# Mixture-of-experts results scattered to token order in the experts stage, with a plain load in the last stage and bf16 place products

## The edit

Every token row in the lists becomes 264 floats wide instead of 192. It holds the 192 features, a second copy of the last 64 of them, and the number of its output row: the token's number for the first choice, and 8192 more for the second. The padding rows point to a scrap area. In `run_experts` one load brings what two brought; VectorE takes the row numbers out of a tile a step before the tile begins; GpSimd scatters each result tile by them, with four indirect transfers of 128 rows, in place of SyncE's store. `combine` then computes no places, and SyncE loads the two results of an image with two plain transfers. In `route` the places come from two bf16 products of 32 columns in place of eight fp32 products of 8 columns, and ScalarE stages the wider rows with four instructions for one. The waits for GpSimd's transfers get the number of transfers as an argument.

```diff
 def route(...):
-        eye, ones = sb("eye4", [P, P], F32), sb("ones4", [P, P], F32)
+        eye, ones, earlier = sb("eye4", [P, P], F32), sb("ones4", [P, P], BF16), sb("earlier4", [P, P], BF16)
-        x_stage = two("x_stage", [P, TB, DIM], F32)
+        x_stage = two("x_stage", [P, TOP, TB, ROW], F32)        # ROW = 2 * P + 8
...
-                                                 x_stage[a][:, c % TB, :], None).then_inc(soft_rows_out[a], 16)
+                                                 x_stage[a][:, c // TB, c % TB, :], None).then_inc(soft_rows_out[a], 16)
...
-                for b in range(TB):
-                    out = rank_ps[:, b * EXPERTS:(b + 1) * EXPERTS]
-                    nc.tensor.matmul(out, small["earlier"][:, :], mask[:, b, :], start=True, stop=False)
-                    last = nc.tensor.matmul(out, ones[:, :], seen[:, b, :], start=False, stop=True)
-                last.then_inc(rank_up, 1)
+                out = rank_ps[:, 0:TB * EXPERTS]
+                nc.tensor.matmul(out, earlier[:, :], mask[:, :, :].rearrange("p b e -> p (b e)"), start=True, stop=False)
+                nc.tensor.matmul(out, ones[:, :], seen[:, 0:TB, :].rearrange("p b e -> p (b e)"), start=False,
+                                 stop=True).then_inc(rank_up, 1)
...
-                nc.scalar.activation(x_stage[a][:, :, :], x_all[:, bass.ds(j * TB, TB), :], ACT.Copy).then_inc(staged_x, 1)
+                for choice in range(TOP):
+                    nc.scalar.activation(x_stage[a][:, choice, :, 0:DIM], x_all[:, bass.ds(j * TB, TB), :], ACT.Copy)
+                    last = nc.scalar.activation(x_stage[a][:, choice, :, DIM:2 * P], x_all[:, bass.ds(j * TB, TB), P:DIM], ACT.Copy)
+                last.then_inc(staged_x, 1)
...
-                nc.vector.tensor_copy(keep["pick_all"][:, bass.ds(j, 1), :].rearrange("p a c -> p (a c)"), flat)
...
-                nc.vector.tensor_copy(keep["rank_all"][:, bass.ds(j, 1), :].rearrange("p a c -> p (a c)"), rank[:, :]).then_inc(rank_steps, 1)
...
+                nc.vector.tensor_scalar(row_id(x_stage[a][:, :, :, :].rearrange("p w b n -> p (w b) n")), small["row_ids"][:, 0:PICKS],
+                                        image_at[:, 0:1], None, ALU.add).then_inc(id_steps, 1)
+                dve.wait_ge(id_steps, START + j * 2 + 1)
+                nc.vector.tensor_scalar(image_at[:, :], image_at[:, :], float(TOKENS), None, ALU.add).then_inc(id_steps, 1)

 def run_experts(...):
             def load(i, a):
                 if not early(i, 2):
                     sp.wait_ge(x_turned, START + i - 1)
+                    sp.wait_ge(ids_taken, START + i - 1)
...
-                src = rows[bass.ds(row, TILE), :].rearrange("(b p) d -> p b d", p=P)
-                sp.dma_start(x_in_sb[a][:, :, 0:DIM], src).then_inc(x_in[a], 16)
-                sp.dma_start(x_in_sb[a][:, :, DIM:2 * P], src[:, :, P:DIM]).then_inc(x_in[a], 16)
-
-            def store(i, a):
-                sp.wait_ge(y_ready, START + i * BANKS + BANKS)
-                sp.dma_start(results[bass.ds(i * TILE, TILE), :].rearrange("(b p) d -> p b d", p=P), y_sb[a][:, :, :]).then_inc(y_out[a], 16)
+                sp.dma_start(x_in_sb[a][:, :, :], rows[bass.ds(row, TILE), :].rearrange("(b p) d -> p b d", p=P)).then_inc(x_in[a], 16)
...
+            def scatter(i, a):
+                pool.wait_ge(y_ready, START + i * BANKS + BANKS)
+                if not early(i, 1):
+                    soft_in_turn(pool, soft_results_out[1 - a], i - 1, 1 - a, TB)
+                pool.wait_ge(wait_taken, START + i)
+                nc.gpsimd.tensor_tensor(idle_pool[:, :], keep["eps"][:, :], keep["eps"][:, :], ALU.add).then_inc(wait_taken, 1)
+                for b in range(TB):
+                    nc.gpsimd.indirect_dma_start(results, bass.IndirectOffsetOnAxis(ap=ids[a][:, b:b + 1], axis=0),
+                                                 y_sb[a][:, b, :], None).then_inc(soft_results_out[a], 16)
...
             def read_down(i, a):
...
-                    in_turn(dve, y_out[a], i - 2, a, 16)
+                    soft_in_turn(dve, soft_results_out[a], i - 2, a, TB)
...
+            def take_ids(j, a, e):
+                in_turn(dve, x_in[a], j, a, 16)
+                if not early(j, 2):
+                    soft_in_turn(dve, soft_results_out[a], j - 2, a, TB)
+                nc.vector.memset(idle[:, :], 0.0)
+                nc.vector.tensor_copy(ids[a][:, :], row_id(x_in_sb[a][:, :, :])).then_inc(ids_taken, 1)
+
-            tiles(dve, step, {2: split_x, 3: split_x_low}, {0: read_down}, no_expert)
+            tiles(dve, step, {2: split_x, 3: split_x_low, 5: take_ids}, {0: read_down}, no_expert)

 def combine(...):
+            def load(i, a):
+                if not early(i, 2):
+                    sp.wait_ge(added, START + (i - 1) * PICKS)
+                for choice in range(TOP):
+                    src = results[bass.ds(i * TOKENS + choice * ALL_TOKENS, TOKENS), :]
+                    sp.dma_start(y[a][:, choice * TB:(choice + 1) * TB, :], src.rearrange("(b p) d -> p b d", p=P)).then_inc(y_in[a], 16)
+
             def store(i, a):
                 sp.wait_ge(out_ready, START + i + 1)
                 sp.dma_start(out[bass.ds(i, 1), :, :, :].rearrange("a p b d -> (a p) b d"), out_sb[a][:, :, :]).then_inc(out_done[a], 16)
 
-            staged(sp, store)
+            staged(sp, load, nothing, store)
...
-        @block.gpsimd
-        def _(pool):
-            def fetch(i, a):
-                pool.wait_ge(slots_ready, START + i * 2 + 2)
-                if not early(i, 2):
-                    pool.wait_ge(added, START + (i - 1) * PICKS)
-...
-                for c in range(PICKS):
-                    nc.gpsimd.indirect_dma_start(y[a][:, c, :], None, results,
-                                                 bass.IndirectOffsetOnAxis(ap=slots[a][:, c:c + 1], axis=0)).then_inc(soft_fetched[a], 16)
...
-            done(nc.vector.tensor_tensor(chosen[:, :, :], wide(keep["numbers"][:, :].unsqueeze(1)), wide(pick), ALU.is_equal))
-            done(nc.vector.tensor_tensor(chosen[:, :, :], chosen[:, :, :], wide(keep["first_slot"][:, :].unsqueeze(1)), ALU.mult))
-            flat = slot_all[:, :, :].rearrange("p i c -> p (i c)")
-            done(nc.vector.tensor_reduce(flat, chosen[:, :, :], AX_X, ALU.add))
-            done(nc.vector.tensor_tensor(flat, flat, keep["rank_all"][:, :, :].rearrange("p i c -> p (i c)"), ALU.add))
```

More of the change, by code:

```diff
@@ L1002 @@
 LIMITS = IMAGES * TOKENS // TILE
+ALL_TOKENS = IMAGES * TOKENS
+ROW = 2 * P + 8
 def staged(eng, *stages):
@@ L1032, in soft_semaphores, with soft_in_turn, row_id, mix @@
     return [ctx.enter_context(nc.semaphore(f"{name}{a}")) for a in range(2)]
-def soft_in_turn(eng, soft, i, a):
+def soft_in_turn(eng, soft, i, a, each):
     if isinstance(i, int):
-        eng.wait_ge(soft, (i - a) // 2 * (16 * PICKS) + 16 * PICKS)
+        eng.wait_ge(soft, (i - a) // 2 * (16 * each) + 16 * each)
     else:
-        eng.wait_ge(soft, i * (8 * PICKS) + (16 * PICKS - 8 * PICKS * a))
-def mix(nc, h, att, ident, w, soft_rows_out, soft_fetched):
+        eng.wait_ge(soft, i * (8 * each) + (16 * each - 8 * each * a))
+def row_id(rows):
+    return rows.bitcast(U32)[:, :, 2 * P]
+def mix(nc, h, att, ident, w, soft_rows_out, soft_results_out):
     with ExitStack() as ctx:
@@ L1057, in mix @@
             "x_all": sb("x_all", [P, IMAGES * TB, DIM], F32),
-            "pick_all": sb("pick_all", [P, IMAGES, PICKS], F32),
-            "rank_all": sb("rank_all", [P, IMAGES, PICKS], F32),
             "share_all": sb("share_all", [P, IMAGES, PICKS], F32),
@@ L1062, in mix @@
             "tile_expert": sb("tile_expert", [P, TILES], I32),
-            "first_slot": sb("first_slot", [P, EXPERTS], F32),
             "numbers": sb("numbers", [P, EXPERTS], F32),
@@ L1066, in mix @@
         }
-        rows = nc.dram_tensor("expert_rows", (EXPERTS * REGION, DIM), F32, kind="Internal").ap()
-        results = nc.dram_tensor("expert_results", (TILES * TILE, DIM), F32, kind="Internal").ap()
+        rows = nc.dram_tensor("expert_rows", (EXPERTS * REGION, ROW), F32, kind="Internal").ap()
+        results = nc.dram_tensor("expert_results", (TOP * ALL_TOKENS + TILE, DIM), F32, kind="Internal").ap()
         prepare(nc, w, keep)
         route(nc, h, att, ident, w["small"], keep, rows, soft_rows_out)
-        run_experts(nc, ident, w["small"], keep, rows, results)
-        combine(nc, keep, results, w["out"], soft_fetched)
+        run_experts(nc, ident, w["small"], keep, rows, results, soft_results_out)
+        combine(nc, keep, results, w["out"])
 def prepare(nc, w, keep):
@@ L1163, in route @@
         small = {}
-        for name in ("wp_a", "wp_b", "wr1_a", "wr1_b", "br1", "wr2", "br2", "b_proj", "earlier", "limits", "before", "tile_numbers"):
+        for name in ("wp_a", "wp_b", "wr1_a", "wr1_b", "br1", "wr2", "br2", "b_proj", "earlier", "limits", "before", "tile_numbers", "row_ids"):
```

(123 more changed lines are left out.)

## The program it belongs to

```python
def ffn(x, W1, b1, W2, b2, Wr1, br1, Wr2, br2):
    h = relu(einsum('bsd,hd->bsh', x, Wr1) + br1)
    score = einsum('bsh,eh->bse', h, Wr2) + br2
    _, idx = top_k(score, 2)
    mask = (one_hot(idx, 8) > 0).any(axis=-2)
    w = softmax(where(mask, score, -inf), axis=-1)
    out = 0
    for e in range(8):
        mid = relu(einsum('bsd,fd->bsf', x, W1[e]) + b1[e])
        out += w[..., e:e + 1] * (einsum('bsf,df->bsd', mid, W2[e]) + b2[e])
    return out

h = tok(x, freq_bands, W)
h = layernorm(h + attn(h))
h = layernorm(h + ffn(h))
```

## The kernel as it stood

| | before |
|---|---|
| median of 3 runs | 5284.25 us (5280.72 to 5289.18) |
| the profiled execution's own time | 5258.01 us, span 5256.2 us |
| PE, DVE, ACT, POOL busy in the span | 4645.1, 3760.5, 3028.3, 261.3 us |
| mean granted TensorE clock in the span | 0.927 |
| `route`: GpSimd's appends | 128, from 4243.2 to 4516.6 us |
| `run_experts`: loads of tiles | 39, from 4526.0 to 5021.5 us |
| `combine`: first VectorE work to the end of the span | 5073.5 to 5256.2 us |

### Profiler output for the unedited kernel

One profiled execution on the slowest core, in us unless ns is written; L12 is line 12 of the kernel. 1 busy time (PEld: TensorE's weight loads), 2 busy tenths in 40 slices (PEclk: granted clock), 3 DMA queues, 4 the chain that ended last, 5 costly groups with the idle time before them and its releaser, 6 DMA issues. The chain is left out here.

```text
span 5256.2 us, 198161 instructions
## 1 busy us (share of the span) xinstructions
PE 4645.1 (88%) x84786; PEld 3694.6 (70%) x84787; DVE 3760.5 (72%) x8487; ACT 3028.3 (58%) x4426; POOL 261.3 (5%) x298
## 2 busy tenths in 40 slices
PE   5999999884999999999999999999997299699950
PEld 4777777643888888888888888888886155477740
DVE  8999999653677777877777777777776444355545
ACT  4777777534566566656666666666663234377740
POOL 0000000000000000000000000000000034200026
PEclk9999999996999999999999999999998577799975
DMA  1100010131000000000000000000000221322223
GB/s 61 40 26 26 26 39 26 35 109 36 15 16 16 22 16 16 18 20 16 16 21 17 16 16 22 16 16 16 22 8 7 114 74 67 98 67 70 66 66 109
DMA packets 186864, 197.26 MB, mean 38 GB/s; under 512 B 86848, under 2 KB 167040, under 8 KB 183552
## 3 DMA queue, kind: packets, MB, share of 16 engines
q1 hardware_dynamic: 173824, 160.79, 10.3%
q0 software_dynamic: 12288, 25.18, 1.6%
HBM read 123.00 MB, written 62.91 MB: 35 GB/s over the span
## 5 line engine op out<-in xcount | busy, mean ns | idle before, releaser
L653 PE MATMUL y_ps<-k_sb,x_sb 128*12 128x256 f16 x58368 | 1707.1, 275 | 13.4 <-DVE x_sb L890 13.0
L653 PEld LDWEIGHTS y_ps<-k_sb,x_sb 128*12 128x12 bf16 x58368 | 1434.3, 88 | 202.6 <-issue 27.9
L772 ACT ACTIVATE y_sb<-y_ps 128x256 f32<-128x256 f32 x912 | 347.6, 381 | 933.2 <-PE y_ps L653 933.2
L781 ACT ACTIVATE k_new<-cos,k_bias 128x512 f32<-128x512 f32 x768 | 520.5, 683 | 166.4 <-PE cos L680 166.3
L663 PEld LDWEIGHTS turned_x<-rows_in,y_sb 128*128 128x128 f32 x3648 | 477.7, 191 | 118.8 <-issue 71.8
L921 DVE CUSTOM_DVE_ANT_0 plan<-plan,u_rows,v_last 128x512 f32<-128x512 f32 x768 | 535.2, 744 | 5.9
L663 PE MATMUL turned_x<-rows_in,y_sb 128*128 128x16 f32 x3648 | 526.8, 258 | 8.6 <-ACT y_sb L772 8.4
L256 PE MATMUL acc<-w_hl,feat_h 128*128 128x384 f16 x2688 | 455.8, 328 | 87.8 <-ACT feat_h L241 87.8
L886 DVE RECIPROCAL x_sb<-turned_x 128x16 f32<-128x16 f32 x864 | 223.3, 258 | 388.4 <-PE turned_x L663 388.3
L795 ACT ACTIVATE plan<-plan,p_bias,p_scale 128x1024 f32<-128x1024 f32 x384 | 464.5, 1238 | 10.6 <-DVE p_scale L932 10.6
L909 DVE TENSOR_TENSOR plan<-k_sb 128x1024 f32<-128x1024 f16 x384 | 459.8, 1218 | 0.0
(11 more groups left out here) (255 smaller groups left out, 7165.2 us busy)
## 6 DMA issues: line engine op xcount, KB each, us to landing
xt<-in_x_dram SPq DMA_DIRECT2D x16, 1280.0 KB, 5.9
x_in_sb<-expert_rows SPq DMA_DIRECT2D x39, 384.0 KB, 3.3
expert_results<-y_sb SPq DMA_DIRECT2D x39, 384.0 KB, 2.5
q_left<-q_parts SPq DMA_DIRECT2D x192, 64.0 KB, 3.1
q_right<-q_parts SPq DMA_DIRECT2D x192, 64.0 KB, 3.0
v_parts<-v_sb SPq DMA_DIRECT2D x16, 408.0 KB, 2.4
v_in_sb<-v_parts SPq DMA_DIRECT2D x48, 136.0 KB, 3.4
h_tokens<-h_sb SPq DMA_DIRECT2D x16, 384.0 KB, 2.5
```

What stands on the lines that cost most here:

```text
L653: last = nc.tensor.matmul(y[a][32 * c:32 * c + XW, :, :], high[:, j, XW * h:XW * (h + 1)], k_sb[s][:, h, :, at:at + P], start=(h == 0 and ...
L772: nc.scalar.activation(y_sb[a][:, :, :], y[a][:, :, :], ACT.Copy).then_inc(rows_read[a], 1)
L781: nc.scalar.activation(k_new[h % 2][:, c, :], cos[:, c % 2, :], ACT.Exp, bias=k_bias[:, 0:1], scale=1.0 / (REG * Q_SCALE ** 2), accum_out= ...
```

## Timing with the edit

New time over old: 0.9833, so faster.

| | before | changed |
|---|---|---|
| median of the timed runs | 5283.01 us (5280.72 to 5289.18) | 5191.53 us (5189.12 to 5199.39) |
| profiled execution's own time, span | 5258.01, 5256.2 us | 5199.39, 5197.3 us |
| until the loads of the expert weights (same code) | 4079.4 us | 4094.5 us |
| preparation and routing, to the first load of a tile | 446.6 us | 430.9 us |
| experts, to the last read-out of a result tile | 543.9 us | 547.2 us |

The ratio is 0.9833, with a 95% interval of 0.9816 to 0.985: 91.5 us less, where 87 were forecast. The spans of the two traces differ by 58.9 us only. The part that both kernels share came out 15.1 us longer in the changed one's trace, and the trace of the kernel before is of an execution 25 us shorter than the median of its timed runs. The changed kernel's trace is of an execution 8 us longer than its median.

A forecast was written before the change was run, and what follows sets the result against it. The prediction took GpSimd's fetches to bound the last stage and TensorE routing, with TensorE full in the experts stage. Its terms, -68 - 24 + 5 = -87 us, took 5284 to 5197 us, range 5165 to 5230.

The forecast's parts named there:

- The last stage: Last stage: plain loads let VectorE pace images at 6.8 us, removing 58 us, plus some 10 for places and first fetches.
- The place products: Routing stage: two bf16 products leave 0.2 us an image of 1.7, removing 24 us over 16 images.
- ScalarE's added copies: Routing stage: three added copies fit into ScalarE's idle time, with 40.95 us of 100 busy.
- The experts: Experts stage: scatters land about 9 us after read-out begins, VectorE asks about 11 us after, so nothing stalls.
- the tail: End of the experts stage: only the last tile shows its scatters, at some 5 us.
- The assumed tile time: Experts stage: a tile takes (5021.5 - 4526.0) / 38 = 13.0 us.
- The feared way to slower: Experts stage: scatters take twice as long, 39 tiles each stall TensorE 3 us, 117 us, giving 5314 us; slower 0.05.

The follow-up runs named there:

- the second set of runs: The changed kernel again with no edit, on one chip with the kernel before (median 5282.6 us): 5195.57 us, ratio 0.9834.

## Looking back

### Why the total was forecast well, and which steps missed

The change made the kernel faster, from 5283.0 to 5191.5 us, because its last stage no longer waits for GpSimd to issue eight indirect transfers an image. With that stage's plain loads alone, and routing and experts as they were, the kernel took 5196.6 us against 5282.0, 85.4 us less: nearly all of the net gain. With the whole change but GpSimd's indirect fetches put back, in token order, it took 5279.4 us, 84 us more than the changed kernel on the same chip. Since those fetches read contiguous rows, the scatter of the rows is not what costs. The issue is: at 0.95 us busy and 0.3 us between two transfers, eight of them fill 10 of an image's 10.4 us, where the plain loads let an image pass in 6.6. That pace accounts for some 60 of the 84 us. The other 20 or so come with unevenly spaced images, whose cause stays open.

**The last stage: mechanism right, size too small.** The prediction let VectorE set the pace afterwards at 6.8 us an image for 10.4, and put the stage at 68 us. VectorE sets it, at 6.6 us, and the traces agree with 68 in a way: from the last read-out of a result tile to the end it is 186.3 us before and 117.7 with the plain loads alone, 68.6 less. But the plain loads alone are worth 85 us in the timed runs. The term was most likely mis-sized because its row for "before" came from an unusually even execution: that one took 5258 us, and the others of the same kernel 5272 to 5291, apart from one of 16380. None of those was traced. But in two other traces with GpSimd's fetches an image took 11.7 and 11.9 us in the mean, and from the last read-out to the end the stage took 205.7 and 211.5 us, not 186.3. In the uneven images an engine starts its next instruction some 3 us late with nothing in the profile to wait for. With plain loads every image takes 6.6 us, in every trace. What makes the late starts was not found.

The Trainium skill, Perfetto Trace Analysis, DMA Optimizations, gives the pattern: if the bottleneck is the making of the descriptors, so that an engine looks busy beside the actual transfer time, balancing the transfers over the engines that can issue them may help. The trace agrees as to the bottleneck: GpSimd was busy 38.80 of 50 us at a DMA share of 0.39. Here all fetches of the stage moved to SyncE, and then the share was 0.52 and the stage 85 us shorter by the timed runs.

**The place products: larger than forecast, when alone.** Two bf16 products for eight fp32 ones were put at 1.5 us an image, 24 us. In the kernel before, with nothing else changed, they gave 31.8 us (5250.2 for 5282.0), 2.0 us an image. The granted TensorE clock of the stage was then 0.79 where it had been 0.69, which the sum had not counted on; no run tells how much of the gain that is. In the changed kernel, going back to fp32 cost only 21.4 us.

**ScalarE's added copies: wrong.** The prediction held that three more copies an image fit into ScalarE's idle time, since it was busy only 41 of 100 us. They don't fit, because the place of the work counts and not its sum alone: the copies come between the exponential and the read of the turned attention rows, and TensorE waits for that read. At this place ScalarE had 4.2 us an image to spare before, but only 0.6 once the products were faster: the forecast counted on idle time that its own other step removes. TensorE's wait for the read grew from 1.3 us an image to 2.8 with faster products, and was 2.9, 3.7 and 3.9 in three traces with the copies as well. Leaving out two of the four staging instructions (1.2 us an image) made the changed kernel 14.2 us faster. Routing, with the preparation of the weights, took 418.5 us with the bf16 products alone, but 436 us in the mean of three traces of the changed code (430.9, 442.6, 434.8). So some 17 us of the products' gain were given back there, and the net gain of that part against 446.6 us is about 10 us, where 24 were forecast. That mean holds VectorE's added work and the wider rows too, so 17 us is not the copies' cost alone. Beside the old fp32 products, with ScalarE's idle time still there, the same additions cost 11 us (457.7 for 446.6), in one trace; where those go was not tried.

**The experts: right that the scatters cause no large stall, the tail larger.** TensorE stayed busy, 99.92 of 100 us, and 477.75 of 480 in a second trace. The whole stage became some 2 to 6 us longer up to its last read-out (547.2 to 549.8 us, against 543.9 to 545.7 in three traces with the old code), for which no cause was tried. The last tile's scatters were put at 5 us: from the last read-out to the end the plain-load stage takes 117.7 us behind a plain store, and 124.7 to 125.1 behind the scatters, so 7 us. The assumed tile time of 13.0 us was taken from the loads, which run ahead; by the read-outs it is (5069.9 - 4554.5) / 38 = 13.6 us, which only gave the row numbers more room.

**The sum.** By parts: 85 us from the last stage, 32 from the products, less 17 in routing, 2 to 6 in the experts and 7 in their tail give 87 to 91 us. With the 10 us that the traces show for routing in place of 32 less 17, it is 82 to 86. Measured were 91.5 us and, in the second set of runs, 87.1. The forecast of 87 came out by luck: a last stage and products taken 17 and 8 us too small made up for copies that were taken as free, for the longer experts stage and for its tail. The feared way to slower, scatters of twice the time, did not come: a scatter took 0.99 us in the median, and a fetch of the last stage 0.95.

### What to carry to other kernels

An engine with idle time is not free for more work: look at which instruction of another engine waits for what comes behind the insertion point, and expect the idle time there to shrink, and that wait to grow, once the other engine gets faster. Where data-dependent indirect transfers pace a thin stage, the scatter can be moved to a stage where GpSimd is idle and another engine is full, at the price of its last landing. And a row from a single execution is a poor measure of an irregular stage: compare its time with the timed runs before a term is built on it.

### What was not expected of the hardware

- The last stage with GpSimd's dense row of indirect fetches is uneven: in two of three traces some half of the images take 10.4 to 10.9 us and the others 11.5 to 14.5, with instructions of VectorE and ScalarE that start 3 us late. The whole kernel's times show it less clearly: with those fetches in token order ten runs spread over 35 us (5262.33 to 5297.41), but twelve runs of the kernel before over 18 us (5272.10 to 5290.58), and four of the changed kernel over 16.
- The same shared code took between 4078.7 and 4094.5 us. In one stretch of it, 1000 to 1050 us, the granted TensorE clock was 0.82 or 0.83 in four traces and 0.54 to 0.58 in the four others, each a mean of stretches at 2.4 and at 1.2 GHz:

```profile
1000.00:1050.00 50.00, 31.79 (x147) 16.56 (x145) 14.71 (x31) 11.70 (x18) 0.00 (x0) 0.83 0.25 80
```

```profile
1000.00:1050.00 50.00, 34.19 (x95) 15.54 (x92) 8.25 (x18) 7.89 (x12) 0.00 (x0) 0.55 0.17 56
```

The first is the kernel before and the second the changed one; TensorE did 95 products there instead of 147. In the 50 us ahead of it TensorE was busy 48 us at a clock of 1.00 in both. It is no matter of the change: the changed kernel with fp32 products had 0.82, and the kernel before with the plain last stage alone 0.58. The first store to `q_parts`, just behind, left at 1044.6 to 1045.7 us in the four traces with the higher clock and at 1054.9 to 1055.8 in the four others, so the lower one cost 10 us there. By the loads of the expert weights the two groups overlap (4078.7 to 4088.7 and 4082.4 to 4094.5 us), so other things vary as well.
